# A vision-transformer block on eight cores: input transfers from two engines, and token tiles of three whole images

## The chip, the cores and the metric

The kernel runs as one program on all 8 cores of a Trainium2 chip. Each core works on 8 of the 64 images by itself; nothing is exchanged between cores. A core has five engines with programs of their own: TensorE (PE, with its weight loads as PEld), VectorE (DVE), ScalarE (ACT), GpSimd (POOL) and SyncE (SP). They meet at semaphores. Transfers are issued by an engine's queue and carried out by 16 DMA engines of the core. The metric is the device time in microseconds (us) of the slowest core, lower is better.

## The reference

The input is 64 images of 96 x 96 x 3 in float32. Three stages follow one another.

```
patches = 16x16x3 patches of each image                  # 36 tokens per image, 768 values each
h  = patches @ W_proj.T + b_proj + pos_emb               # 36 x 256 per image; pos_emb is the same for each image
a  = attention(layernorm(h))                             # 16 heads of 16; per head and pair of tokens:
                                                         #   sim = q.k / 4 / (|temperature| + 0.1)
                                                         #   w = sigmoid(sum over 5 f of alpha*sin(2 pi sim/f + phi))
                                                         #   w is divided by its row sum; out = w @ v, then Wo, bo
h  = h + (layernorm(a) * gamma + beta)
h  = h + ffn(layernorm(h))                               # W_exp (256 -> 1024), butterfly of 10 stages, gelu,
                                                         #   butterfly of 10 stages, W_con (1024 -> 256)
```

The position embedding has 36 rows of 256, one for each patch place, and repeats for every image.

## The kernel before, in words

A core has 8 x 36 = 288 tokens. They are held in tiles with tokens as partitions: `TT = 96` tokens each, `NT = 3` tiles (L31, L32). 96 is two images and two thirds, so the three tiles hold different stretches of the repeated position embedding, and `pos` is an array of 3 x 256 per partition.

**Loads.** SyncE issues 20 transfers in a fixed order (L277 to L296), each with a semaphore `loaded[name]`: the token weights in two halves (`tok_a`, `tok_b`), the patches of the three tiles (`x0`, `x1`, `x2`, already transposed in memory), small constants, `proj` (b_proj, one row of 1 KB read once for each partition) and `pos`, the factors of the butterflies (`up_low`, `up_high`, `down_high`, `down_low`), and the weights `w_exp`, `wqk`, `w_con`, `wvo`. In memory's names these are `w_tok`, `xT`, `small`, `row_proj`, `pos`, `f_...`, `w_exp`, `w_attn`, `w_con`.

**Token stage.** PE multiplies each tile's patches with the token weights in 6 products (`tokens`, L334; the profile shows each float32 product as two instructions). GpSimd adds `proj` to `pos` once for each tile (L810). VectorE adds that to the product (`token_tile`, L854), and takes statistics; GpSimd takes the power -0.5 of the variance (L752); VectorE normalises (`normed`, L875). PE turns each tile to features as partitions (`ln_turn`, L345), and ScalarE copies the result into `xnT0` (L599).

**Butterfly matrices.** The ten stages of each butterfly are turned into two block-diagonal factors (low and high half), which are then multiplied into W_exp or W_con. The factors grow from the loaded numbers in five steps (`grow`, on VectorE L893 for up_low and down_high, on GpSimd L759 for up_high and down_low) and are then placed into zeroed matrices (`place_matrices`, on ScalarE L644 for up_low and down_high, on VectorE L905 for up_high and down_low). In VectorE's program the five growths of up_low stand between the statistics of the first tile and its normalisation. PE's folds with up_low and `w_exp` (`fold_up_low`, L460) follow the turns of tiles 0 and 1; the result goes through memory and back, issued by SyncE.

**Attention.** When `xnT0` is complete, GpSimd copies it apart (`x_main`, `x_rest`, L818, L825), then waits for `up_high` and `down_low` and grows both in turns (L830), and then computes arguments of the sine. PE meanwhile projects k and q and computes scores. VectorE drains k, places up_high and down_low, and begins the sine chain of 10 rounds (`fraction`, writing `n`, L916), in which GpSimd, VectorE and ScalarE hand on to one another. Values, output projection, second normalisation and the feed-forward network follow.

The order of the work on each engine is the order in which its program is written; there is no scheduler. PE's results go through six PSUM banks in a fixed rotation.

## Time and profile before

| | |
|---|---|
| time, median of 3 runs | 115.55 us (115.24 to 116.27) |
| profiled execution, span of its slowest core (core 2) | 123.5 us; the page gives no time beside the span |
| spans of the 8 cores in it | 110.9 to 123.5 us |
| PE busy, slowest core | 98.0 us, 79% |
| VectorE / ScalarE / GpSimd busy | 53.9 / 49.1 / 47.1 us |
| moved by DMA | 11.30 MB, mean 92 GB/s over the span |

The page shows the slowest core of one execution. A busy PE is not PE at its peak, as its instructions are pipelined, and the clock it was granted in a stretch (PEclk) is given as a share of full speed. A query can be put to each core. An idle time shown as `[6.11 <-DMA pos<-in_pos]` behind an instruction says that its engine stood idle for 6.11 us before it and what ended that.

### The profile page before, as it was taken

To read this page: it belongs to the slowest core of one execution; us is meant where nothing else is said; L and a number is where in the kernel's file an instruction comes from. 1 tells how busy PE (TensorE), PEld (TensorE's weight loads), DVE (VectorE), ACT (ScalarE), POOL (GpSimd) and SP (SyncE) were. 2 spreads that over 40 slices of the span, in tenths; PEclk is the share of its full clock that TensorE was granted. 3 is DMA by queue.
4 is the path that set the end of the run, shared out by engine and by line. 5 is a ranking of instruction groups with operands and counts; after the bars stand their busy time and mean duration, and the time that the engine had idled before them with its cause. 6 is when DMAs were issued, how large, how long until landed. Compare 5 with 4: busy or idle time off the path is not lost.

```text
span 123.5 us, 1989 instructions; the slowest of 8 cores (110.9 to 123.5 us)
## 1 busy us (share of the span) xinstructions
PE 98.0 (79%) x568; PEld 71.2 (58%) x568; DVE 53.9 (44%) x154; ACT 49.1 (40%) x98; POOL 47.1 (38%) x74
## 2 busy tenths in 40 slices
PE   2879169999840699980099999999799997999990
PEld 3756046866620588950055474555479796677770
DVE  5015174455099666899869330112129533000002
ACT  0000008688901977799997621010000240622210
POOL 7930441153894999999699000000002200000000
PEclk9999955999998559996555555555555569999999
DMA  3997999979926800945500000000000010000002
GB/s 24 256 231 144 288 325 362 229 128 307 167 61 168 173 0 0 223 122 142 197 3 0 0 0 0 0 0 0 0 5 0 1 1 0 0 0 8 0 0 96
DMA packets 6544, 11.30 MB, mean 92 GB/s; under 512 B 1669, under 2 KB 5030, under 8 KB 6022
## 3 DMA queue, kind: packets, MB, share of 16 engines
q1 hardware_dynamic: 6534, 11.18, 37.0%
q8 instruction: 5, 0.08, 0.3%
q14 instruction: 5, 0.04, 0.1%
HBM read 8.78 MB, written 2.40 MB: 91 GB/s over the span
## 4 chain that ended last, share of the span: by engine, by line
PE 46%; DMA 15%; SPq 9%; issue 9%; DVE 9%; ACT 5%; POOL 4%; DVEq 0%; POOLq 0%; ACTq 0%
DMA f_down_low<-in_down_low 15%; SPq L275 9%; PE bank L417 8%; PE bank L422 8%; PE bank L499 6%; PE bank L506 6%; PE bank L492 6%; PE bank L446 5%; DVE acc L931 3%; PE bank L485 3%; PE bank L332 2%; PE bank L458 2%; ACT v_main L597 2%; POOL n L799 2%; DVE diag_up_high L849 1%
## 5 line engine op out<-in xcount | busy, mean ns | idle before, releaser
L791 POOL TENSOR_SCALAR u<-s,inv_freq,turns 128x288 f32<-128x288 f32 (+1 forms) x20 | 17.9, 904 | 1.5 <-DVE n L916 1.5
L417 PE MATMUL bank<-v_main,acc 128*36 128x68 f32 x64 | 10.7, 323 | 6.7 <-ACT v_main L597 6.7
L341 PE MATMUL bank<-w_tok,xT 128*96 128x256 f32 x36 | 11.0, 469 | 5.4 <-DMA xT<-in_x 5.2
L417 PEld LDWEIGHTS bank<-v_main,acc 128*36 128x36 f32 x64 | 6.7, 166 | 13.2 <-issue 13.2
L757 POOL TENSOR_TENSOR rstd<-var,half_pow 96x3 f32<-96x3 f32 x2 | 1.7, 862 | 28.8 <-DVE var L873 28.8
L931 DVE SCALAR_TENSOR_TENSOR acc<-n,small,acc 128x288 f32<-128x288 f32 (+1 forms) x24 | 11.7, 541 | 0.8 <-ACT n L638 0.6
L341 PEld LDWEIGHTS bank<-w_tok,xT 128*96 128x96 f32 x36 | 6.9, 201 | 8.9 <-issue 6.3
L470 PE MATMUL bank<-w_con,diag_down_high 128*128 128x256 f32 x16 | 6.3, 562 | 5.8 <-ACT s L597 5.8
L422 PE MATMUL bank<-v_rest,acc 32*36 32x136 f32 x32 | 10.6, 433 | 0.0
L638 ACT ACTIVATE n<-n 128x648 f32<-128x648 f32 x10 | 7.5, 747 | 7.7 <-DVE n L916 7.7
L916 DVE SCALAR_TENSOR_TENSOR n<-n,u 128x648 f32<-128x648 f32 x10 | 8.4, 844 | 4.3 <-POOL n L799 4.2
L499 PE MATMUL bank<-xnT,w_up 128*128 128x288 f32 x32 | 8.8, 408 | 0.9 <-DVE xnT L849 0.9
L506 PE MATMUL bank<-gT,w_down 128*128 128x288 f32 x32 | 8.8, 408 | 0.1
L470 PEld LDWEIGHTS bank<-w_con,diag_down_high 128*128 128x128 f32 x16 | 4.5, 297 | 7.2 <-issue 6.2
L799 POOL TENSOR_SCALAR n<-u 128x648 f32<-128x648 f32 x10 | 7.5, 752 | 2.9 <-DVE acc L931 1.1
L597 ACT ACT_TABLE_LOAD x1 | 1.3, 1283 | 18.3 <-DVE grown_up_low L902 18.3
L458 PE MATMUL bank<-diag_down_low 128*128 128x128 f32 x40 | 6.6, 336 | 2.2 <-POOL diag_down_low L802 2.2
L1112 DVE TENSOR_TENSOR u<-bank,hT 128x288 f32<-128x288 f32 x2 | 0.9, 458 | 16.0 <-PE bank L506 15.9
L458 PEld LDWEIGHTS bank<-diag_down_low 128*128 128x128 f32 x40 | 6.4, 253 | 2.1 <-issue 2.1
L492 PE MATMUL bank<-w_con,diag_down_low 128*128 128x256 f32 x16 | 7.5, 653 | 0.0
L499 PEld LDWEIGHTS bank<-xnT,w_up 128*128 128x128 f32 x32 | 6.0, 190 | 2.6 <-issue 1.1
L506 PEld LDWEIGHTS bank<-gT,w_down 128*128 128x128 f32 x32 | 6.0, 190 | 2.1 <-issue 0.5
(110 smaller groups left out, 167.8 us busy)
## 6 DMA issues: line engine op xcount, KB each, us to landing
w_exp<-in_w_exp SPq DMA_DIRECT2D x1, 1028.0 KB, 15.1
up_scratch<-half_up SPq DMA_DIRECT2D x1, 1028.0 KB, 9.9
w_exp<-up_scratch SPq DMA_DIRECT2D x4, 257.0 KB, 4.7
w_attn<-in_w_attn SPq DMA_DIRECT2D x2, 512.0 KB, 17.1
w_con<-in_w_con SPq DMA_DIRECT2D x1, 1024.0 KB, 15.3
down_scratch<-half_down SPq DMA_DIRECT2D x4, 256.0 KB, 4.0
w_con<-down_scratch SPq DMA_DIRECT2D x1, 1024.0 KB, 5.5
xT<-in_x SPq DMA_DIRECT2D x3, 288.0 KB, 6.9
```

The source lines that it names most:

```text
L275: sp.dma_start(dst, src).then_inc(loaded[name], 16)
L341: ins = pe.matmul(b[0:TT, 0:E], xT[:, tt, k, :], w_tok[:, k, :], start=(k == 0), stop=(k == KC - 1))
L417: pe.matmul(out, acc[:, hg, par * MAIN + img * TOK:par * MAIN + (img + 1) * TOK], v_main[:, img, 2 * hg + par, :].rearrange("p (h w) -> p ...
L422: ins = pe.matmul(b[rows, c0:c0 + HPG * VW], acc[band, hg, q0:q0 + TOK], v_rest[band, quad, hg].rearrange("p h w -> p (h w)"), start=False ...
L458: pe.matmul(held[1][:, E:E + P], matrix("down_low", 0), matrix("down_low", 1), start=True, stop=True)
L470: ins = pe.matmul(b[:, j * E:(j + 1) * E], matrix("down_high", 2 * c + j), w_con[:, 2 * c + j, :], start=True, stop=True)
L492: ins = pe.matmul(b[:, j * E:(j + 1) * E], matrix("down_low", 2 * c + j), w_con[:, 2 * c + j, :], start=True, stop=True)
L499: ins = pe.matmul(b[:, 0:TOKENS], w_up[:, k, m * P:(m + 1) * P], xnT1[:, k, :], start=(k == 0), stop=(k == EC - 1))
L506: ins = pe.matmul(held[ek][:, 0:TOKENS], w_down[:, m, ek * P:(ek + 1) * P], gT[:, m, :], start=(m == 0), stop=(m == NB - 1))
L791: pool.tensor_scalar(u[:, c % 2, columns], s[:, hg, columns], inv_freq[:, f:f + 1], turns[:, at:at + 1], ALU.mult, ALU.add).then_inc(u_oth ...
L799: pool.tensor_scalar(n[:, c % NBUF, :], u[:, c % 2, :], 1.0, ROUND, ALU.mult, ALU.add).then_inc(rounded, 1)
L931: ins = dve.scalar_tensor_tensor(out=dst, in0=src, scalar=al, in1=dst, op0=ALU.mult, op1=ALU.add)
```

## The change

Two things are done.

First, the 20 input transfers are divided. SyncE issues 8 (x0, tok_b, x2, w_exp, wqk, w_con, up_high, gamma), and ScalarE issues 12 at the start of its program (tok_a, x1, small, pos, proj, up_low, down_high, wvo, bv, down_low, beta, bo).

Second, the token tiles are of 108, 108 and 72 tokens, three, three and two whole images. Each tile then begins at the first patch of an image, so one array of 108 x 256 positions serves all three; it is loaded and added to `proj` once. Every operation on a token tile takes the rows of its tile (`rows_of`, `token_range`). The patches of all tiles lie in one array. Since the last tile has fewer rows and some operations read all tiles together, GpSimd sets the last tile's means and variances to 1 at the start (`mv`), and VectorE's `mean` waits for that.

SyncE's issues before, from the sixth transfer on (ahead of them: both halves of w_tok, x0, small, x1); L275 is the helper that issues, and the names are destination and source:

```order
L275 DMA row_proj<-in_rows 96x256
L275 DMA pos<-in_pos 96x768
L275 DMA f_up_low<-in_up_low 128x496
L275 DMA xT<-in_x 128x576
L275 DMA w_exp<-in_w_exp 128x2056
L275 DMA w_attn<-in_w_attn 128x1024
L275 DMA f_down_high<-in_down_high 128x496
L275 DMA w_con<-in_w_con 128x2048
L275 DMA w_attn<-in_w_attn 128x1024
L275 DMA row_bv<-in_rows 128x256
L275 DMA f_up_high<-in_up_high 128x496
L275 DMA f_down_low<-in_down_low 128x496
```

SyncE's issues now, from the first:

```order
L286 DMA xT<-in_x 128x648
L286 DMA w_tok<-in_w_tok 128x768
L286 DMA xT<-in_x 128x432
L286 DMA w_exp<-in_w_exp 128x2056
L286 DMA w_attn<-in_w_attn 128x1024
L286 DMA w_con<-in_w_con 128x2048
L286 DMA f_up_high<-in_up_high 128x496
L286 DMA row_gamma<-in_rows 108x256
L301 DMA up_scratch<-half_up 128x8x257 [waits bank_drained5,bank_drained0,bank_drained1,bank_drained2,bank_drained3,bank_drained4]
```

w_exp is now SyncE's fourth and f_up_high its seventh, where there were nine and fifteen ahead of them.

ScalarE's program now, from its second transfer (the first is a half of w_tok) up to its first computing instruction:

```order
L595 DMA xT<-in_x 128x648
L595 DMA small<-in_small 128x223
L595 DMA pos<-in_pos 108x256
L595 DMA row_proj<-in_rows 108x256
L595 DMA f_up_low<-in_up_low 128x496
L595 DMA f_down_high<-in_down_high 128x496
L595 DMA w_attn<-in_w_attn 128x1024
L595 DMA row_bv<-in_rows 128x256
L595 DMA f_down_low<-in_down_low 128x496
L595 DMA row_beta<-in_rows 108x256
L595 DMA row_bo<-in_rows 1x256
L598 ACTIVATE diag_up_low<-grown_up_low 32x8x32 [waits diag_cleared,up_low_grow_step]
```

So pos, row_proj and f_up_low are the fourth to sixth of this queue, f_down_low the tenth. The first computing instruction is the same as before, now behind twelve issues.

GpSimd before, after the zeroed matrices, with the waits of each instruction:

```order
L803 MEMSET ones_row 1x96
L804 MEMSET half_pow 96x3
L805 MEMSET v_main 128x2176
L806 MEMSET v_rest 128x544
L748 TENSOR_TENSOR pos<-pos,row_proj 96x256 [waits pos_loaded,proj_loaded]
L748 TENSOR_TENSOR pos<-pos,row_proj 96x256 x2
L752 TENSOR_TENSOR rstd<-var,half_pow 96x1 [waits pool_init,var0_ready]
L752 TENSOR_TENSOR rstd<-var,half_pow 96x1 [waits var0_ready] x2
L818 TENSOR_SCALAR x_main<-xnT 128x512 [waits bank_drained3,bank_drained4,bank_drained5]
```

GpSimd now:

```order
L817 MEMSET ones_row 1x108
L818 MEMSET half_pow 108x3
L819 MEMSET mv 108x3x2
L820 MEMSET v_main 128x2176
L821 MEMSET v_rest 128x544
L761 TENSOR_TENSOR pos<-pos,row_proj 108x256 [waits pos_loaded,proj_loaded]
L765 TENSOR_TENSOR rstd<-var,half_pow 108x1 [waits pool_init,var0_ready]
L765 TENSOR_TENSOR rstd<-var,half_pow 108x1 [waits var0_ready]
L765 TENSOR_TENSOR rstd<-var,half_pow 72x1 [waits var0_ready]
```

The positions take one addition, and a memset of `mv` has come in. The rest keeps its place.

```diff
-TT = 96
-NT = TOKENS // TT
+TT = 3 * TOK
+TILES = [(a, min(TT, TOKENS - a)) for a in range(0, TOKENS, TT)]
+NT = len(TILES)
...
-        pos = sb("pos", TT, NT, E)
+        pos = sb("pos", TT, E)
...
-        xT = sb("xT", P, NT, KC, TT)
+        xT = sb("xT", P, KC * TOKENS)
...
+        def token_range(tt):
+            return slice(TILES[tt][0], TILES[tt][0] + TILES[tt][1])
+
+        def rows_of(tt):
+            return slice(0, TILES[tt][1])
+
+        def patches(tt):
+            at, rows = TILES[tt]
+            return slice(KC * at, KC * (at + rows))
+
         def o_tile(tt):
-            return held[tt // 2][0:TT, (tt % 2) * E:(tt % 2 + 1) * E]
+            return held[tt // 2][rows_of(tt), (tt % 2) * E:(tt % 2 + 1) * E]
...
-            load("tok_a", w_tok[:, 0:KC // 2, :], t["w_tok"][:, 0:KC // 2, :])
-            load("x0", xT[:, 0], t["x"][0])
+            load("x0", xT[:, patches(0)], t["x"][:, patches(0)])
             load("tok_b", w_tok[:, KC // 2:, :], t["w_tok"][:, KC // 2:, :])
-            load("small", small[:, :], t["small"])
-            load("x1", xT[:, 1], t["x"][1])
-            load("proj", row_proj[:, :], t["rows"][0].partition_broadcast(TT))
-            load("pos", pos[:, :, :], t["pos"])
-            load("up_low", factors["up_low"][:, :], t["up_low"])
-            load("x2", xT[:, 2], t["x"][2])
+            load("x2", xT[:, patches(2)], t["x"][:, patches(2)])
             load("w_exp", w_exp[:, :, :], t["w_exp"])
             load("wqk", w_attn[:, 0:2], t["w_attn"][:, 0:2])
-            load("down_high", factors["down_high"][:, :], t["down_high"])
             load("w_con", w_con[:, :, :], t["w_con"])
-            load("wvo", w_attn[:, 2:4], t["w_attn"][:, 2:4])
-            load("bv", row_bv[:, :], t["rows"][3].partition_broadcast(P))
             load("up_high", factors["up_high"][:, :], t["up_high"])
-            load("down_low", factors["down_low"][:, :], t["down_low"])
-            load("beta", row_beta[:, :], t["rows"][2].partition_broadcast(TT))
-            load("bo", row_bo[:, :], t["rows"][4:5, :])
             load("gamma", row_gamma[:, :], t["rows"][1].partition_broadcast(TT))
...
+                x = xT[:, patches(tt)].rearrange("p (k c) -> p k c", k=KC)
                 for k in range(KC):
                     if k == KC // 2:
                         pe.wait_ge(loaded["tok_b"], 16)
-                    ins = pe.matmul(b[0:TT, 0:E], xT[:, tt, k, :], w_tok[:, k, :],
+                    ins = pe.matmul(b[rows_of(tt), 0:E], x[:, k, :], w_tok[:, k, :],
                                     start=(k == 0), stop=(k == KC - 1))
...
-                    ins = flip(b[:, k * TT:(k + 1) * TT], xn[:, tt, k * P:(k + 1) * P], TT)
+                    ins = flip(b[:, k * TT:k * TT + TILES[tt][1]], xn[rows_of(tt), tt, k * P:(k + 1) * P], TILES[tt][1])
...
+            def load(name, dst, src):
+                act.dma_start(dst, src).then_inc(loaded[name], 16)
+
...
+            load("tok_a", w_tok[:, 0:KC // 2, :], t["w_tok"][:, 0:KC // 2, :])
+            load("x1", xT[:, patches(1)], t["x"][:, patches(1)])
+            load("small", small[:, :], t["small"])
+            load("pos", pos[:, :], t["pos"])
+            load("proj", row_proj[:, :], t["rows"][0].partition_broadcast(TT))
+            load("up_low", factors["up_low"][:, :], t["up_low"])
+            load("down_high", factors["down_high"][:, :], t["down_high"])
+            load("wvo", w_attn[:, 2:4], t["w_attn"][:, 2:4])
+            load("bv", row_bv[:, :], t["rows"][3].partition_broadcast(P))
+            load("down_low", factors["down_low"][:, :], t["down_low"])
+            load("beta", row_beta[:, :], t["rows"][2].partition_broadcast(TT))
+            load("bo", row_bo[:, :], t["rows"][4:5, :])
             place_matrices("up_low")
...
+            pool.memset(mv[:, :, NT - 1, :], 1.0).then_inc(pool_init, 1)
...
             pool.wait_ge(loaded["pos"], 16)
             pool.wait_ge(loaded["proj"], 16)
-            for tt in range(NT):
-                add_row(pos[:, tt, :], pos[:, tt, :], row_proj[:, :], pos_ready)
-            pool.wait_ge(pool_init, 2)
+            add_row(pos[:, :], pos[:, :], row_proj[:, :], pos_ready)
+            pool.wait_ge(pool_init, 3)
...
-                dve.wait_ge(pos_ready, tt + 1)
-                drain(dve.tensor_tensor(h0[:, tt, :], b[0:TT, 0:E], pos[:, tt, :], ALU.add), "tok", tt)
+                dve.wait_ge(pos_ready, 1)
+                rows = rows_of(tt)
+                drain(dve.tensor_tensor(h0[rows, tt, :], b[rows, 0:E], pos[rows, :], ALU.add), "tok", tt)
...
                 dve.wait_ge(stats_ready[w], tt + 1)
-                dve.bn_aggr(mv[:, w, tt, :], stats[:, w, tt, :]).then_inc(mv_ready[w], 1)
+                dve.wait_ge(pool_init, 3)
+                dve.bn_aggr(mv[rows_of(tt), w, tt, :], stats[rows_of(tt), w, tt, :]).then_inc(mv_ready[w], 1)
...
-        "pos": np.tile(i["L0_tok_pos_emb"], (IMGS, 1)).reshape(NT, TT, E).transpose(1, 0, 2),
+        "pos": np.tile(i["L0_tok_pos_emb"], (TT // TOK, 1)),
...
     x = i["x"].reshape(CORES, IMGS, GRID, PATCH, GRID, PATCH * CH).transpose(0, 3, 5, 1, 2, 4)
-    x = x.reshape(CORES, KC, P, NT, TT).transpose(0, 3, 2, 1, 4)
+    x = x.reshape(CORES, KC, P, TOKENS).transpose(0, 2, 1, 3)
+    x = np.concatenate([x[:, :, :, at:at + rows].reshape(CORES, P, KC * rows) for at, rows in TILES], 2)
```

## Rows read from the trace of the kernel before

**Rows 1.** Cores: us from first to last instruction, mean granted TensorE clock.

```profile
core 0: 110.9 us, clock 0.892
core 1: 112.2 us, clock 0.878
core 2: 123.5 us, clock 0.765
...
core 4: 112.5 us, clock 0.848
```

**Rows 2.** Chain of waits, core 4: start us, us, what.

```profile
12.54 18.58 DMA f_down_low<-in_down_low
...
38.80 0.85 DVE n L916
```

**Rows 3.** Timeline, core 4, GpSimd: start us, us, engine, line, operation, idle before.

```profile
13.27 2.08 POOL L748 TENSOR_TENSOR pos<-pos,row_proj 96x256 f32<-96x256 f32 x3 [6.11 <-DMA pos<-in_pos]
...
25.05 1.67 POOL L825 TENSOR_SCALAR x_rest<-xnT 128x64 f32<-128x64 f32 x8
30.83 0.21 POOL L765 TENSOR_SCALAR grown_up_high<-f_up_high 128x16 f32<-128x16 f32 x1 [4.11 <-DMA f_up_high<-in_up_high]
31.26 0.20 POOL L765 TENSOR_SCALAR grown_down_low<-f_down_low 128x16 f32<-128x16 f32 x1 [0.22 <-DMA f_down_low<-in_down_low]
```

**Rows 4.** Timeline, GpSimd's first growths: core 1 (first two rows), core 0 (last).

```profile
30.39 0.20 POOL L765 TENSOR_SCALAR grown_up_high<-f_up_high 128x16 f32<-128x16 f32 x1 [1.60 <-DMA f_up_high<-in_up_high]
30.91 0.20 POOL L765 TENSOR_SCALAR grown_down_low<-f_down_low 128x16 f32<-128x16 f32 x1 [0.32 <-DMA f_down_low<-in_down_low]
...
29.27 0.20 POOL L765 TENSOR_SCALAR grown_down_low<-f_down_low 128x16 f32<-128x16 f32 x1 [0.26 <-DMA f_down_low<-in_down_low]
```

**Rows 5.** Timeline, VectorE's first n: core 1, then core 0.

```profile
38.45 1.58 DVE L916 SCALAR_TENSOR_TENSOR n<-n,u 128x648 f32<-128x648 f32 x2
...
36.25 0.92 DVE L916 SCALAR_TENSOR_TENSOR n<-n,u 128x648 f32<-128x648 f32 x1
```

**Rows 6.** Timeline, core 4, VectorE: the start of growing up_low.

```profile
14.96 0.42 DVE L849 COPY grown_up_low<-f_up_low 128x16 f32<-128x16 f32 x1
```

**Rows 7.** Timeline, core 4, ScalarE: its first work.

```profile
17.42 1.28 ACT L597 ACT_TABLE_LOAD   x1 [17.42 <-DVE grown_up_low L902]
```

**Rows 8.** Timeline, core 4, PE: third token tile, first folds.

```profile
15.61 4.49 PE L341 MATMUL bank<-w_tok,xT 128*96 128x256 f32 x12 [2.91 <-DMA xT<-in_x]
...
20.68 2.85 PE L463 MATMUL bank<-w_exp,diag_up_low 128*128 128x257 f32 x12
```

**Rows 9.** Timeline, core 4, SyncE's queue: issue start us, us.

```profile
3.86 0.42 SPq L275 DMA_DIRECT2D pos<-in_pos  x1
4.32 0.43 SPq L275 DMA_DIRECT2D f_up_low<-in_up_low  x1
...
5.48 0.99 SPq L275 DMA_DIRECT2D w_exp<-in_w_exp  x1
...
14.63 0.45 SPq L275 DMA_DIRECT2D row_gamma<-in_rows  x1
```

**Rows 10.** DMA, core 4: transfer, queue, count, KB each, us from issue to landing.

```profile
w_exp<-in_w_exp SPq DMA_DIRECT2D x1, 1028.0 KB, 14.2
...
pos<-in_pos SPq DMA_DIRECT2D x1, 288.0 KB, 9.2
...
f_up_low<-in_up_low SPq DMA_DIRECT2D x1, 248.0 KB, 9.3
```

**Rows 11.** Windows, core 4: busy us by engine, PEclk, DMA share, GB/s.

```profile
9.00:12.00 3.00, 2.50 (x12) 1.65 (x11) 1.66 (x18) 0.00 (x0) 0.00 (x0) 1.00 0.69 170
...
18.00:21.00 3.00, 2.84 (x13) 1.94 (x13) 1.78 (x6) 2.81 (x7) 0.56 (x1) 0.82 0.99 354
```

**Rows 12.** Timeline, core 0, PE: the first folds.

```profile
21.00 4.53 PE L463 MATMUL bank<-w_exp,diag_up_low 128*128 128x257 f32 x12
```

More of the change, by code:

```diff
@@ L439, in out_bias_row @@
                 for tt in range(NT):
-                    pe.matmul(o_tile(tt), ones_row[:, :], row_bo[:, :], start=(tt != 1), stop=False,
+                    pe.matmul(o_tile(tt), ones_row[:, rows_of(tt)], row_bo[:, :], start=(tt != 1), stop=False,
                               skip_group_check=True)
@@ L751, in inv_std @@
                 pool.wait_ge(var_ready[w], tt + 1)
-                pool.tensor_tensor(rstd[:, w, tt:tt + 1], var[:, w, tt:tt + 1], half_pow[:, 0:1], ALU.pow)\
+                pool.tensor_tensor(rstd[rows_of(tt), w, tt:tt + 1], var[rows_of(tt), w, tt:tt + 1], half_pow[rows_of(tt), 0:1],
+                                   ALU.pow)\
                     .then_inc(rstd_ready[w], 1)
@@ L880, in normed @@
                     wait_filled(dve, "lnT", 0, tt)
-                dve.tensor_scalar(xn[:, tt, :], src[:, tt, :], mv[:, w, tt, 0:1], rstd[:, w, tt:tt + 1],
+                rows = rows_of(tt)
+                dve.tensor_scalar(xn[rows, tt, :], src[rows, tt, :], mv[rows, w, tt, 0:1], rstd[rows, w, tt:tt + 1],
                                   ALU.subtract, ALU.mult).then_inc(xn_ready[which], 1)
@@ L1005, in out_stats @@
                 dve.wait_ge(o_summed, min(2 * (tt // 2) + 2, NT))
-                dve.bn_stats(stats[:, 1, tt, :], o_tile(tt)).then_inc(stats_ready[1], 1)
+                dve.bn_stats(stats[rows_of(tt), 1, tt, :], o_tile(tt)).then_inc(stats_ready[1], 1)
             def centred(tt):
                 dve.wait_ge(mv_ready[1], tt + 1)
-                dve.scalar_tensor_tensor(out=oc[:, tt, :], in0=o_tile(tt), scalar=mv[:, 1, tt, 0:1],
-                                         in1=row_gamma[:, :], op0=ALU.subtract, op1=ALU.mult).then_inc(oc_ready, 1)
+                rows = rows_of(tt)
+                dve.scalar_tensor_tensor(out=oc[rows, tt, :], in0=o_tile(tt), scalar=mv[rows, 1, tt, 0:1],
+                                         in1=row_gamma[rows, :], op0=ALU.subtract, op1=ALU.mult).then_inc(oc_ready, 1)
             def residual(tt):
@@ L1017, in residual @@
                 dve.wait_ge(hb_ready, tt + 1)
-                dve.scalar_tensor_tensor(out=h1[:, tt, :], in0=oc[:, tt, :], scalar=rstd[:, 1, tt:tt + 1],
-                                         in1=hb[:, tt, :], op0=ALU.mult, op1=ALU.add).then_inc(h1_ready, 1)
+                rows = rows_of(tt)
+                dve.scalar_tensor_tensor(out=h1[rows, tt, :], in0=oc[rows, tt, :], scalar=rstd[rows, 1, tt:tt + 1],
+                                         in1=hb[rows, tt, :], op0=ALU.mult, op1=ALU.add).then_inc(h1_ready, 1)
             def residual_stats(tt):
                 dve.wait_ge(h1_ready, tt + 1)
-                dve.bn_stats(stats[:, 2, tt, :], h1[:, tt, :]).then_inc(stats_ready[2], 1)
+                dve.bn_stats(stats[rows_of(tt), 2, tt, :], h1[rows_of(tt), tt, :]).then_inc(stats_ready[2], 1)
             def constants():
```

19 lines of the change are left out of this document (10 added, 9 removed).

## The prediction

> **What bounds the kernel now.** I read the list of cores first. The profiled execution is shown by its core 2 with a span of 123.5 us, while core 0 needs 110.9 and core 4 needs 112.5 [rows 1]. The page gives no time of its own for that execution beside the span. Core 2 has a low mean clock (0.765, against 0.848 to 0.892 on cores 0, 1 and 4), so some 11 us of its span are clock and not order of work. The timed runs lie at 115.24 to 116.27 with a median of 115.55. That fits an execution whose longest core is one like core 4, with about 3 us around its span. I make the sum on core 4, the longest of the undisturbed ones, and carry differences to the median: 115.55 - 112.5 = 3.05 us are added to a span.
>
> Second, the chain of waits of core 4. It doesn't begin with compute: it is the SP queue issuing transfers, then 18.58 us of one transfer, f_down_low, which lands at 31.12, and then GpSimd growing matrices, VectorE placing them, and the first n of the sine chain at 38.80 [rows 2]. From 38.80 the span has 73.7 us left. In that part the change touches only tile heights (below).
>
> Third, the timeline of GpSimd, the engine that waits there. It has finished x_rest at 25.05 + 1.67 = 26.72, then sits idle 4.11 us for f_up_high and another 0.22 for f_down_low [rows 3]. On core 1 the same two waits are 1.60 and 0.32, on core 0 there is none for the first and 0.26 for the second [rows 4]. So the landing of the last factors ends last on cores 1 and 4, and on core 0 it is compute. First n on the three: 36.25, 38.45, 38.80 [rows 2, 5]. What remains is 110.9 - 36.25 = 74.65, 112.2 - 38.45 = 73.75 and 73.7: nearly equal, so the difference at the first n is the difference of the spans.
>
> Fourth, the start. GpSimd adds proj to pos at 13.27 after waiting 6.11 us for pos [rows 3]; VectorE, past the first tile's sum and statistics, begins to grow up_low at 14.96 [rows 6]. ScalarE waits 17.42 us for that growth before it does anything [rows 7], and the fold on PE begins at 20.68 [rows 8]. The positions and up_low thus start everything that computes, while w_exp, issued at 5.48, has landed after 14.2 us, at 19.7 [rows 9, 10].
>
> **The change, part by part.**
>
> *Bytes.* By the sizes in [rows 10], and the shapes for those not shown, the 17 transfers up to f_down_low carry 6323.5 KB. They take from about 2.0 us to 31.12, which is 217 KB/us. All 20 carry 6516.5 KB; afterwards 6372.5, since pos shrinks from 288 to 108 and the three broadcast rows grow from 96 to 108 each. Those 144 KB are 0.7 us at that pace.
>
> *Two queues.* SP now carries x0, w_tok's second half, x2, w_exp, wqk, w_con, up_high, gamma (3844 KB); ScalarE carries the other twelve (2528.5 KB). For the wait of GpSimd to vanish on core 4, up_high must be there by 26.7. It lands after 3736 KB of SP's queue and by then all of ScalarE's too, so 6264.5 KB in 24.7 us: 254 KB/us, 17% over today's mean. Is there room? In the window 18 to 21 us the one queue moved 354 GB/s (346 KB/us), in the window 9 to 12 only 170 (166 KB/us) with the DMA engines busy 0.69 [rows 11]. [...] I take it that 254 is reached. Then the two waits of [rows 3] go, 4.33 us on core 4, 1.92 on core 1, 0.26 on core 0. The spans become 108.2, 110.3 and 110.65: core 0 is now the longest and the gain is 112.5 - 110.65 = 1.85 us. What is late next is GpSimd's x_rest, so the token stage.
> The Trainium skill says in "DMA: Bandwidth & Descriptors", section "Issuing engines are not separate DMA queues", that transfers issued from several engines run on the same 16 DMA engines and interleave, and that this saves the issue time only. By that rule the pace stays 217 and the term is 0; it is rival one.
>
> *The start.* I take the queues to share by bytes. proj is fifth on ScalarE: 1035.5 KB there and as many on SP, 2071; up_low is sixth, 2567 KB. Bounds of the pace: today's 1839.5 KB up to pos in 3.86 + 9.2 - 2.0 = 11.1 us, 166 KB/us [rows 9, 10], and the 254 from above. The positions are then complete at 14.5 or 10.2 (now 13.1), up_low is there at 17.5 or 12.1 (now 4.32 + 9.3 = 13.6). VectorE's program has the growth ahead of the first normalised tile, so up_low decides: its start moves from 14.96 to between 17.5 and 12.1. I take the middle pace, 210, nearest to the mean of all windows: 14.2, a gain of 0.7 us that goes through fold, projections and x_rest one for one. Both ends stay for the range: +2.5 and -2.8.
>
> *Work that goes.* GpSimd adds the positions once and not three times: 2.08 us for three [rows 3], so 1.4 go. They are hidden: the first addition is all that tile 0 needs, and GpSimd idles behind them. Zero. If the cover were gone it would cost nothing either, since it is a removal. The new memset of mv is one small GpSimd instruction ahead of pos, in the 6.11 us of idle; VectorE's means wait for it but it is over before 7 us. Zero.
>
> *Tile heights.* Three tiles stay, now of 108, 108 and 72 rows. Instructions on VectorE are as many as before, with the same 256 columns, and none gets a longer row. On PE the token products stay 18 with 256 columns. x0 is 36 KB larger, 0.2 us at 217 KB/us; x1's products wait for nothing that pos doesn't cover. x2 (216 KB) is third on its queue and comes some 4 us sooner; on core 4 its products took 4.49 us at a low clock and ended at 20.10, still 0.6 ahead of the fold [rows 8], so this is worth nothing there. PE will idle longer before the fold, and the fold may run at the low clock: 4.53 us on core 0 against 2.85 on core 4 for the same twelve rows [rows 8, 12]. Core 0 pays that already, and it is the core on which the sum ends.
>
> *Issue on ScalarE.* Twelve issues stand ahead of its first work. SP's twenty ended at 14.63 + 0.45 [rows 9]; ScalarE's first work comes after 17.4. Zero, with 2.3 us of cover.
>
> *Sum:* 112.5 - 1.85 - 0.7 = 109.95, plus 3.05: **113.0 us**, 2.2% faster.
>
> **Rivals.**
>
> *One, same: the pace stays.* up_high then lands at 2.0 + 6264.5/217 = 30.9 against 30.7 now, so core 4 keeps its wait. The start is late by up to 2.5 us at 166 KB/us, which core 4 hides in its 4.11 us of wait, but core 0 doesn't: 110.9 + 2.5 = 113.4. The time is 115.7 to 116.4, say 116.0. For it speaks that the DMA engines are already busy 0.99 of the time in one of the two windows [rows 11]; against it the other window, where they are not and move half as much. Chance 0.17.
>
> *Two, slower: the queues take turns.* If the DMA engines give each queue a turn per transfer or per row and not per byte, the rows of w_exp (8.2 KB) and w_con (8 KB) stand between the short ones of ScalarE's queue. pos then comes with w_exp, proj with wqk, and up_low with w_con: 4771.5 KB have to move before up_low. At 254 KB/us that is 20.8 us, 5.8 after today's start of the growth; core 0, with no wait to hide it in, gets 110.9 + 5.8 = 116.7, so 119.8 us. At 217 it would be 9.0 and 123. It decides from the point where up_low lands after 16.8 us (14.96 plus the 1.85 of the first term), a pace below 322 KB/us. For it speaks that the short, urgent transfers and the 8 KB rows are now on different queues; against it, that no trace here has two queues in it, and that overlap would also raise the pace. Chance 0.25.
> In the Trainium skill, "DMA: Bandwidth & Descriptors", section "Queues, rings and completion order", each DMA engine goes round robin between the queues packet by packet, not byte by byte. No row here can show that yet; by it this rival would hold.
>
> *Three: the clock.* A core whose low-clock stretch doesn't end costs up to 11 us [rows 1]. Moving the start moves where PE is idle. I give 0.06 to a change of more than 3 us either way from this.
>
> **How the numbers follow.** Forecast 0.52, rival one 0.17, rival two 0.25, clock 0.06. The forecast's own bounds: 110.65 - 2.8 + 3.05 = 110.9 below, and 115.0 above, if the start gains nothing and half of the first term comes. The range 110.6 to 118.0 holds the forecast, rival one, and the part of rival two in which the pace rises past 254; what is left out is the rest of rival two, some 0.16, and a little below. Over 1% (1.2 us, about what the measurement can tell) faster: the forecast and a small part of rival two with the clock, 0.57. Within 1%: 0.18. Slower: 0.25.
>
> **What would show it.** Right: GpSimd's first growth of up_high with no wait on its transfer on cores 1 and 4, first n at 34 to 36 us on all cores, GB/s over 260 from 9 to 24 us, GpSimd's pos addition at about 12. Wrong by rival one: up_high lands at 30 to 31 as before. Wrong by rival two: VectorE waits for f_up_low after the first tile's statistics, w_exp lands before proj, and PE's fold starts after 22. The sum also fails if ScalarE's first activation is late because its queue is still issuing, and if the remainder behind the first n, 73.7 to 74.7 us, is not what it was.

## The result, and the profile after

The changed kernel takes 124.60 us (124.48 to 125.09), the kernel before 115.91 beside it (115.24, 115.55, 116.27 and 126.26). The ratio is 1.075, 95% interval 1.068 to 1.082: slower by 7.5%, where 113.0 and a range up to 118.0 had been forecast. Executions in which cores are granted a lower clock, whatever the kernel, are left out of the ratios below, and e9 and e11 to e16, which have too few others, are read by landings and by the spans of their full-clock cores (mean clock 0.86 or more; the kernel before has a median of 112.7 to 112.8 us by that count). The profiled execution took 124.62 us. Its cores, by span and mean granted clock (compare [rows 1]):

```profile
core 0: 120.9 us, clock 0.831
core 1: 120.7 us, clock 0.859
...
core 6: 122.9 us, clock 0.833
```

All eight are long (119.4 to 122.9) at much the same clock (0.831 to 0.859), so this is order of work. Core 6 is the longest. Its chain of waits (start us, us, what):

```profile
3.90 22.21 DMA f_up_low<-in_up_low
31.81 5.07 PE bank L461 x12
```

The chain of before ran through the landing of f_down_low at 31.12 [rows 2]. Now it starts with one transfer, f_up_low, from its issue at 3.90 to its landing at 26.1. The timelines of VectorE (four rows), GpSimd (two), ScalarE and PE on core 6:

```profile
24.38 0.42 DVE L872 TENSOR_TENSOR h<-bank,pos 108x256 f32<-108x256 f32 x1 [8.90 <-POOL pos L761]
...
26.21 0.17 DVE L863 COPY grown_up_low<-f_up_low 128x16 f32<-128x16 f32 x1 [0.87 <-DMA f_up_low<-in_up_low]
...
44.93 2.19 DVE L863 COPY diag_down_low<-grown_down_low 32x256 f32<-32x256 f32 x4
47.15 1.09 DVE L934 SCALAR_TENSOR_TENSOR n<-n,u 128x648 f32<-128x648 f32 x1
...
23.56 0.72 POOL L761 TENSOR_TENSOR pos<-pos,row_proj 108x256 f32<-108x256 f32 x1 [16.34 <-DMA row_proj<-in_rows]
...
39.92 0.41 POOL L779 TENSOR_SCALAR grown_up_high<-f_up_high 128x16 f32<-128x16 f32 x1
...
28.13 1.28 ACT L598 ACT_TABLE_LOAD   x1 [28.13 <-DVE grown_up_low L920]
...
31.60 5.27 PE L461 MATMUL bank<-w_exp,diag_up_low 128*128 128x257 f32 x12
```

Row by row against before: the addition to pos starts at 23.56, not 13.27 [rows 3], and it waits for proj; the growth of up_low starts at 26.21, not 14.96 [rows 6]; ScalarE works from 28.13, not 17.42 [rows 7]; the fold starts at 31.60, not 20.68, and its first twelve instructions take 5.27 us (4.03 to 5.38 over the cores), not 2.85 [rows 8]. PE is idle from about 18 us, and from 21 to 37 us its granted clock is near half, 1.2 GHz, as the page shows (core 6, 40 slices of 3.07 us, in tenths):

```profile
PE   2947940001899983799940079999997987999990
...
PEclk9999996555559999679995555557999999999999
```

GpSimd's first growth has no wait for a transfer any more (4.11 in [rows 3]), but comes at 39.92. The first n is at 47.15, not 38.80 [rows 2]. The transfers that decide, on the same core (KB each, us from issue to landing):

```profile
w_exp<-in_w_exp SPq DMA_DIRECT2D x1, 1028.0 KB, 14.0
...
w_con<-in_w_con SPq DMA_DIRECT2D x1, 1024.0 KB, 21.2
...
f_up_low<-in_up_low ACTq DMA_DIRECT2D x1, 248.0 KB, 22.2
```

w_exp, wanted last, lands at 16.4 us; proj comes after it, up_low 0.7 us behind w_con (25.4). It took 22.2 us for 248 KB against 9.3 [rows 10]. Those are the signs of rival two. One thing differs from it: proj is nearly as late as up_low. VectorE stood idle 6.06 to 8.96 us for the addition to pos, and behind that at most 1.09 us for up_low (not at all on cores 4 and 7). The windows of core 4 (compare [rows 11]) show the pace:

```profile
9.00:12.00 3.00, 2.51 (x12) 2.07 (x13) 0.00 (x0) 0.00 (x0) 0.00 (x0) 1.00 1.04 317
15.00:18.00 3.00, 1.19 (x6) 0.52 (x4) 1.23 (x15) 0.00 (x0) 0.00 (x0) 1.00 1.01 217
18.00:21.00 3.00, 0.00 (x0) 0.00 (x0) 0.00 (x0) 0.00 (x0) 0.00 (x0) 0.66 0.94 257
```

The thin stretch of 170 GB/s at 9 to 12 us has gone from there, and come back later. Summed from the trace's transfer records, in the mean of the cores, 3.37 MB have landed by 15 us (2.86 before), but 5.77 by 25 us (5.78 before). The pace was not raised; the large rows were only moved to the front.

### The profile page after: what moved, and what is told of

The parts are those of the page before. It is cut to its first block, busy times and chain, and to the rows that moved or that the text cites. A ratio compares the mean times of both kernels' runs of the same rounds, so it can differ in the third digit from the quotient of the medians.

```text
span 122.9 us, 1997 instructions; the slowest of 8 cores (119.4 to 122.9 us)
## 1 busy us (share of the span) xinstructions
PE 87.1 (71%) x568; PEld 64.3 (52%) x568; DVE 53.8 (44%) x154; ACT 49.3 (40%) x98; POOL 46.1 (37%) x73
## 4 chain that ended last, share of the span: by engine, by line
PE 45%; DMA 18%; issue 11%; DVE 10%; POOL 6%; ACT 6%; ACTq 2%; DVEq 1%; POOLq 0%
DMA f_up_low<-in_up_low 18%; PE bank L497 7%; PE bank L415 6%; PE bank L504 6%; PE bank L420 6%; PE bank L461 5%; PE bank L354 3%; DVE acc L949 3%; PE bank L490 3%; POOL u L805 3%; POOL n L813 2%; ACT v_main L598 2%; PE bank L456 2%; ACTq L595 2%; PE bank L329 2%
## 5 line engine op out<-in xcount | busy, mean ns | idle before, releaser
L805 POOL TENSOR_SCALAR u<-s,inv_freq,turns 128x288 f32<-128x288 f32 (+1 forms) x20 | 18.1, 914 | 1.3 <-ACT s L598 1.3
L415 PE MATMUL bank<-v_main,acc 128*36 128x68 f32 x64 | 8.7, 276 | 8.5 <-ACT v_main L598 8.5
L949 DVE SCALAR_TENSOR_TENSOR acc<-n,small,acc 128x288 f32<-128x288 f32 (+1 forms) x24 | 12.4, 567 | 1.2 <-ACT n L639 1.1
L415 PEld LDWEIGHTS bank<-v_main,acc 128*36 128x36 f32 x64 | 5.5, 139 | 13.7 <-issue 13.6
L329 PE MATMUL bank<-small,xn 108*128 108x108 f32 (+1 forms) x12 | 2.5, 299 | 14.0 <-DVE xn L899 14.0
L771 POOL TENSOR_TENSOR rstd<-var,half_pow 108x3 f32<-108x3 f32 x2 | 1.7, 866 | 22.3 <-DVE var L890 22.3
L339 PE MATMUL bank<-w_tok,xT 128*108 128x256 f32 (+1 forms) x36 | 8.2, 382 | 2.5 <-DMA w_tok<-in_w_tok 2.5
L329 PEld LDWEIGHTS bank<-small,xn 108*128 108x128 f32 (+1 forms) x12 | 1.6, 169 | 15.2 <-issue 14.8
L420 PE MATMUL bank<-v_rest,acc 32*36 32x136 f32 x32 | 8.6, 361 | 0.0
L339 PEld LDWEIGHTS bank<-w_tok,xT 128*108 128x108 f32 (+1 forms) x36 | 5.7, 163 | 4.9 <-issue 3.2
L1132 DVE TENSOR_TENSOR u<-bank,hT 128x288 f32<-128x288 f32 x2 | 0.9, 458 | 16.0 <-PE bank L504 15.9
L468 PE MATMUL bank<-w_con,diag_down_high 128*128 128x256 f32 x16 | 5.6, 516 | 2.9 <-ACT s L598 2.9
```

The source lines that it names most:

```text
L329: return pe.transpose(out, in_, ident[0:rows, 0:rows])
L339: ins = pe.matmul(b[rows_of(tt), 0:E], x[:, k, :], w_tok[:, k, :], start=(k == 0), stop=(k == KC - 1))
L415: pe.matmul(out, acc[:, hg, par * MAIN + img * TOK:par * MAIN + (img + 1) * TOK], v_main[:, img, 2 * hg + par, :].rearrange("p (h w) -> p ...
L420: ins = pe.matmul(b[rows, c0:c0 + HPG * VW], acc[band, hg, q0:q0 + TOK], v_rest[band, quad, hg].rearrange("p h w -> p (h w)"), start=False ...
L805: pool.tensor_scalar(u[:, c % 2, columns], s[:, hg, columns], inv_freq[:, f:f + 1], turns[:, at:at + 1], ALU.mult, ALU.add).then_inc(u_oth ...
L949: ins = dve.scalar_tensor_tensor(out=dst, in0=src, scalar=al, in1=dst, op0=ALU.mult, op1=ALU.add)
```

## The experiments

Theory A: each DMA engine serves the two queues in turns row by row, whatever a row's size. Theory B, formed later: reads of one address by all partitions hold the DMA engines. "Growth" below is VectorE's first growth of up_low, with the range over the eight cores of the profiled execution.

| kernel | queues, tiles | ratio to before [95%] | growth, us | first n, us |
|---|---|---|---|---|
| before | 1, 96 | | 14.6 to 15.8 | 36.3 to 38.8 |
| changed | 2, 108 | 1.075 [1.068, 1.082] | 24.0 to 26.4 | 44.1 to 47.2 |
| e1 | 1, 108 | 1.001 [0.995, 1.007] | 16.1 to 18.1 | 37.9 to 40.4 |
| e2 | 2, 96 | 1.065 [1.057, 1.072] | 21.5 to 25.5 | 42.6 to 47.0 |
| e3 | 2, 108, w_exp held | 1.021 [1.012, 1.030] | 16.1 to 19.0 | 37.3 to 41.7 |
| e4 | 2, 108, aligned | 1.002 [0.995, 1.010] | 16.2 to 19.7 | 37.4 to 39.4 |
| e5 | 1, 96 + 12 | 0.999 [0.996, 1.003] | 15.3 to 16.2 | 37.8 to 40.2 |
| e6 | 2, w_exp in 1 KB rows | 1.036 [1.027, 1.046] | 18.3 to 20.1 | 39.7 to 43.5 |
| e7 | e6 with 96 + 12 | 1.038 [1.032, 1.045] | 17.4 to 20.2 | 40.2 to 43.5 |
| e8 | changed with 96 + 12 | 1.066 [1.058, 1.073] | 22.4 to 25.6 | 43.3 to 45.9 |
| e17 | 1, 96, own rows | 0.970 [0.963, 0.976] | 13.1 to 14.4 | 34.0 to 35.4 |
| e18 | 1, 96 + 12, own rows | 0.969 [0.962, 0.976] | 13.0 to 13.8 | 33.6 to 34.6 |

**The two parts apart.** e1 is the changed kernel with all loads issued by SyncE in before's order; e2 is before with the loads divided as in the change:

```diff
-            load("proj", row_proj[:, :], t["rows"][0].partition_broadcast(TT))
-            load("pos", pos[:, :, :], t["pos"])
-            load("up_low", factors["up_low"][:, :], t["up_low"])
...
         def _(act):
+            def load(name, dst, src):
+                act.dma_start(dst, src).then_inc(loaded[name], 16)
...
+            load("pos", pos[:, :, :], t["pos"])
+            load("proj", row_proj[:, :], t["rows"][0].partition_broadcast(TT))
+            load("up_low", factors["up_low"][:, :], t["up_low"])
```

> The token tiles of 108, 108 and 72 rows with one array of positions, but all 20 input transfers on SyncE's queue in the order of the kernel before. Theory T (the queues take turns, so the short rows on ScalarE's queue wait behind the 8 KB rows of SyncE's; the tiles cost nothing): pos, now 108 KB, lands at about 12.3 us where it landed at 13.1, f_up_low at about 13, and the time is 114.5 to 115.6, not slower than before. Rival R1 (the tiles themselves cost: transfers to 108 partitions, taller tiles): 118 or more, with a late landing of pos or longer token work in the trace. Rival R2 (both parts are slow together only): like T.

> The tiles of 96 rows and 288 KB of positions of the kernel before, but the transfers divided over the two queues and ordered as in the changed kernel. Theory T: pos and row_proj land with or behind w_exp and wqk, at 20 to 24 us, and f_up_low at 24 to 27; the time is 124 to 126. Rival R1: 115 to 117, as the tiles are the cause. Rival R2: between, 118 to 121.

e2 has 6.5 of the 7.5%, e1 nothing that can be told. The loss is the queues'. e1 missed its expectation in two points: up_low landed at 15.4 to 17.6 us and not near 13, and the median of the executions in the ratio is 116.4 us, above 115.6.

**Is it the lateness of up_low?** e3 holds w_exp and what follows it on SyncE until up_low has landed (`sp.wait_ge(loaded["up_low"], 16)` ahead of it). e4 deals the transfers so that those wanted together stand beside each other: SyncE tok_a, tok_b, small, proj, x2, wqk, w_con, up_high, bv, gamma; ScalarE the rest, from x0, x1, pos, up_low on. e11 is the kernel before, one queue, with a single line moved:

```diff
-            load("up_low", factors["up_low"][:, :], t["up_low"])
...
             load("w_con", w_con[:, :, :], t["w_con"])
+            load("up_low", factors["up_low"][:, :], t["up_low"])
```

> The changed kernel, but SyncE waits until f_up_low has landed before it issues w_exp, wqk, w_con, up_high and gamma. So nothing with rows of 4 KB or more from SyncE's queue competes with the short transfers. Theory T: row_proj lands by 11 us and f_up_low by 13, first n about as before, but w_exp then lands only at about 17 to 20; the time is 114 to 117.5. Rival R3 (it is not turn-taking: the short transfers are slow by themselves on ScalarE's queue, as they are broadcasts or go to 108 partitions): row_proj still lands after 18 us and the time stays above 121.

> The changed kernel with both queues, but divided so that the transfers due together stand at the same place of both: SyncE tok_a, tok_b, small, proj, x2, wqk, w_con, up_high, bv, gamma; ScalarE x0, x1, pos, up_low, w_exp, down_high, wvo, down_low, beta, bo. Theory T: with turns per transfer or per row, proj and f_up_low are fourth in both queues and have 1990 KB ahead, so they land at 11 to 13 us, f_up_high and f_down_low at 28 to 30; the time is 113.5 to 115.5. Rival R4 (two queues on the same DMA engines are slow in any order): 119 or more.

> The kernel before, one queue, with the transfer of up_low moved behind w_con and nothing else changed: it should land near 25, about where the changed kernel has it. If the lateness of up_low alone makes the changed kernel slow, VectorE stands behind the first tile's statistics until then, the first fold starts near 30 (20.3 to 22.3 before, 29.4 to 31.6 changed), and the time is 122 to 125. If proj's lateness or the two queues themselves matter as well, it stays below 121.

e3 brings up_low back to 15.4 to 17.8 us, and now PE waits for w_exp (22 to 26): most of the loss goes. Its ratio rests on executions at 118.4 and 118.8 us, and two more took 121.1, so it missed the expected 117.5. e4 takes the loss away with the same two queues (116.9 us in the median, where up to 115.5 was expected, so no gain). e11 is the clearest. Its core 1, VectorE, PE, and VectorE's first n:

```profile
24.29 0.17 DVE L849 COPY grown_up_low<-f_up_low 128x16 f32<-128x16 f32 x1 [8.95 <-DMA f_up_low<-in_up_low]
...
29.85 5.40 PE L463 MATMUL bank<-w_exp,diag_up_low 128*128 128x257 f32 x12
...
45.88 0.92 DVE L916 SCALAR_TENSOR_TENSOR n<-n,u 128x648 f32<-128x648 f32 x1
```

and three of its four cores with the higher clocks:

```profile
core 0: 121.3 us, clock 0.859
core 1: 121.3 us, clock 0.843
...
core 7: 119.5 us, clock 0.871
```

proj and pos were early there (the addition at 12.8 to 14.5), there was one queue, and yet first n (44.7 to 46.9) and spans are those of the changed kernel. So a late up_low is enough for the whole loss. In the changed kernel it is not alone: proj keeps VectorE from reaching the growth until at most 1.09 us before it starts, so an earlier up_low alone, with all else in place, would have given back no more than that. The slow fold is there in e11 too: PE had been idle, and the first twelve instructions took 5.40 us.

**What is a turn?** e6 brings w_exp in as eight rows of 1028 B per partition, and PE's fold reads it there; the other loads are the changed kernel's. e8 and e7 are the changed kernel and e6 with proj and pos each loaded as 96 and 12 rows.

```diff
+        w_exp_in = sb("w_exp_in", P, NB, E + 8)
...
-            load("w_exp", w_exp[:, :, :], t["w_exp"])
+            load("w_exp", w_exp_in[:, :, 0:E + 1], t["w_exp"])
```

> The changed kernel, with w_exp loaded into a buffer of its own whose blocks are apart, so that the same bytes arrive as eight rows of 1028 B per partition and no longer one of 8224. Theory A (each DMA engine takes the two queues in turns row by row, whatever a row's size): up_low is the sixth row of ScalarE's queue and now stands beside SyncE's third row of w_exp, not beside w_con; with some 2.55 MB ahead it lands near 14 (24.0 to 26.1 in the changed kernel), while w_exp's last row stands beside ScalarE's eleventh and lands near 23; the first fold at 22 to 24 (29.4 to 31.6), the time 116 to 119. Rival (a turn is a whole transfer, or a queue is served by what it has outstanding): w_exp lands at 15 to 17 and up_low at 24 to 26 as in the changed kernel, the time 124 to 125.

> The changed kernel with proj and pos loaded as 96 and 12 rows and nothing else. This gives ScalarE's queue two rows more ahead of up_low on some DMA engines. By theory A of the turns (row by row) up_low still stands beside w_con and lands at 25 to 27, the time within 1 us of the changed kernel's 124.6; proj lands at 18 to 21, as in e2 with its 96 rows, if the 108 rows were what held it to 23.5.

> As e6, with proj and pos loaded as 96 and 12 rows. If the 108 rows cost nothing: as e6 within 0.5%. If they leave four DMA engines ahead: pos, proj and up_low land up to 1 us sooner than in e6, the time up to 1 us below e6's.

The landings on core 1 of e6:

```profile
w_exp_in<-in_w_exp SPq DMA_DIRECT2D x1, 1028.0 KB, 24.8
...
f_up_low<-in_up_low ACTq DMA_DIRECT2D x1, 248.0 KB, 15.0
```

Same bytes, same place in the queue, other row size: w_exp lands some 10 us later (23.7 to 28.3; 15.0 on core 1 of the changed kernel), up_low some 6 us sooner (18.2 to 20.0). So a turn is neither a transfer nor a share of bytes. Rows started by SyncE's and by ScalarE's queue on core 1, counted in the transfer records in stretches of 2 us:

```
from us           8        10       12      14      16       18
changed kernel    132/135  84/69    74/82   62/58   34/38    36/41
e6                171/167  230/200  79/72   88/80   146/129  174/147
```

In the changed kernel one row of 8 KB goes for each row of 1 or 2 KB, at equal counts. In e6 the counts stay nearly equal up to 16 us, then lean to SyncE's, by 1.5 at 20 to 22 us (184/120); why is open. The Trainium skill ("DMA: Bandwidth & Descriptors", section "Queues, rings and completion order") has each DMA engine go round robin between the queues packet by packet, with a packet of about 9 to 17 descriptors typical. The round robin agrees. In these counts a turn looks like one row, or little more. In e6 packets of 16 rows of w_exp against the 8 rows that a transfer of 128 partitions has on one of 16 engines would have made them 2 to 1. Turns of eight rows on both sides would not, but a row of 8 KB takes 0.5 us in the mean, so the counts of half a microsecond would swing; on core 0 of the changed kernel they are 13/12, 14/14, 18/16 and 14/13 from 9.5 us on. No record says which engine carried a row, so this is the nearest that the trace comes. The time of e6 was a miss, 120.9 against 116 to 119 expected: up_low came at 18 to 20 us and not at 14. The pace is part of it (2.69 MB by 15 us, 4.03 by 20), but not all: 3410 to 3910 KB had landed when up_low was complete, not 2.55 MB. A transfer is complete with the last of its parts, and up_low's first four of 16 were there at 10.9 to 13.8 us; "The tiles" below says why. e7 gained nothing that can be told over e6. e8 stayed within 1 us of the changed kernel as expected, with up_low at 22.3 to 25.5 us, a little sooner than the 25 to 27.

**The pace.** In each kernel so far there is a stretch in which the DMA engines are busy and little arrives, and it stands where proj is read: all partitions read the same kilobyte (`partition_broadcast`). Before has a second one where bv is read. e12, e12b and e17 are one kernel: before, with the rows laid out in memory once for each partition.

```diff
-            load("proj", row_proj[:, :], t["rows"][0].partition_broadcast(TT))
+            load("proj", row_proj[:, :], t["rows"][0, 0:TT])
...
-        "rows": np.stack([i["L0_tok_b_proj"], attn["gamma"], attn["beta"], attn["bv"][v_cols], attn["bo"]]),
+        "rows": np.stack([i["L0_tok_b_proj"], attn["gamma"], attn["beta"], attn["bv"][v_cols], attn["bo"]])[:, None, :].repeat(P, 1),
```

bv, beta, gamma and bo alike.

> The kernel before, with each of the four broadcast rows (proj, bv, beta, gamma) laid out in memory once for every partition, so that each partition reads its own kilobyte and not all the same one. The same bytes land in the same order. Theory B (the DMA engines lose time on reads of one address by all partitions: core 1 has 46 KB landing in the microsecond after 9 and 85 in the one after 25, and its rows of 1 KB take up to 18 times those of an undisturbed stretch): the dips go, pos lands 1 us sooner, up_high and down_low 1 to 3 us sooner, the first n by 37.3 on the slow cores, and the time is 1 to 2 us below before. Rival (the dips are the shared memory's, or belong to the stretch and not to the address): landings within 0.5 us and the time within 1%.

> The kernel before with the broadcast rows laid out once for each partition, as e12, again for a ratio. Theory B (reads of one address by all partitions hold the DMA engines): 2 to 3 us below before, 112.5 to 114, ratio 0.975 to 0.985. Rival (e12's undisturbed cores flatter it): within 1%.

> The kernel of e12 and e12b once more. By the undisturbed cores of those runs (median span 109.3 to 109.7 against 112.8 before) 112.3 to 113.5, ratio 0.97 to 0.98. If theory B were wrong and those cores a choice of the lucky ones: within 1% of before.

e12 and e12b: growth from 13.0, full-clock cores at a median of 109.7 and 109.3 us. e17: 112.28 us against 115.80, medians of the 4 and 10 executions in its ratio. Core 1 of e17 in two windows (busy us by engine, PEclk, DMA share, GB/s):

```profile
9.00:11.00 2.00, 1.33 (x7) 0.77 (x6) 1.43 (x16) 0.00 (x0) 0.00 (x0) 1.00 1.01 291
23.00:26.00 3.00, 3.00 (x14) 2.12 (x13) 0.11 (x1) 2.41 (x8) 1.61 (x7) 0.94 0.91 320
```

and the same two of core 1 of the kernel before:

```profile
9.00:11.00 2.00, 1.36 (x7) 0.80 (x6) 1.43 (x16) 0.00 (x0) 0.00 (x0) 1.00 0.92 114
23.00:26.00 3.00, 3.00 (x11) 2.31 (x10) 1.58 (x6) 1.39 (x4) 0.00 (x0) 0.57 0.78 111
```

114 becomes 291 GB/s and 111 becomes 320, with the same bytes in the same order. The rows of 1 KB took 153 ns each on that core in the mean and now take 51 (89 to 176 and 51 to 60 over the cores), at a median of 46 in both. In the mean of the cores 6.47 MB have landed by 25 us, not 5.78. On core 4 of e17 GpSimd:

```profile
12.00 2.08 POOL L748 TENSOR_TENSOR pos<-pos,row_proj 96x256 f32<-96x256 f32 x3 [4.82 <-DMA pos<-in_pos]
...
26.20 0.20 POOL L765 TENSOR_SCALAR grown_up_high<-f_up_high 128x16 f32<-128x16 f32 x1 [0.82 <-DMA f_up_high<-in_up_high]
```

The wait of 4.11 us that the change set out against [rows 3] is 0.82 (at most 1.27 on the other cores), with the order of before and one queue.

**Both together.**

> The changed kernel with the same layout of the rows. Theory B: the stretch from 15 to 21, in which core 1 of the changed kernel moves 91 to 214 KB in a microsecond, goes at 300 or more; w_con and with it up_low land 2 to 4 us sooner, near 22.5, and the time is 120 to 122.5. Since the turns row by row stay, it is still slower than before by 3% or more. Rival: up_low at 24 to 26 and 124 to 125 us.

> Tiles of three images and two queues, with the transfers dealt so that those beside each other in the two queues are wanted at the same time: SyncE tok_a, tok_b, x1, up_low, x2, w_exp, w_con, up_high, bv, gamma; ScalarE x0, small, proj, pos (96 and 12 rows each), down_high, wqk, wvo, down_low, beta, bo. Theory A (turns row by row): up_low, the fourth of its queue, lands at 12 to 14, x2 by 16, w_exp by 20, the first fold starts by 21.5, and up_high and down_low land at 28.5 to 30 with GpSimd waiting less than 1 us for them; the time is 114.5 to 116.5. Rival (two queues slow the small rows in themselves): up_low after 15, the time above 117.

> e12 with its transfers dealt to two queues in e9's plan, tiles of 96. If two queues raise the pace in themselves: more than the 6.5 MB of e12 landed by 25 us, up_high and down_low 1 us or more before e12's 25.2 to 27.9, and the time 0.5 to 1.5 us below e12b. If what e9 and the changed kernel gained at the end of the inputs came only from the order: the same bytes by 25 us and within 0.5 us of e12b.

> Both parts of the change, with the transfers dealt as in e9 and the rows laid out for each partition. If the parts add nothing to e12b: 112.5 to 114. If two queues gain in themselves: the lowest of all, 111.5 to 113. In either case the parts of the change can be had without its loss, and it stays below the kernel before.

e13 moved the growth to 20.2 to 24.2, 3.2 us sooner in the mean, and kept the turns; its fastest execution took 122.59, a little above the 120 to 122.5 expected. e9 had up_low at 13.5 to 15.9 us (12 to 14 expected), growth at 16.0 to 18.1, up_high and down_low at 27.6 to 29.5, and seven of its cores at 111.1 to 112.9 us in the profiled execution: about the kernel before. In e14 and e16 the bytes landed by 25 us are those of e12 (6.52 and 6.45 MB), and w_exp lands up to 22 us, so that PE waited for it on five cores of e14. Their full-clock cores have medians of 110.6 and 109.8 us, against 109.3 (e12b) and 108.7 (e15) with one queue. These are few cores, but nothing speaks for a gain of two queues in themselves.

**The tiles.** e5 is e1 with proj and pos as 96 and 12 rows (shown for pos; GpSimd waits for both parts); e15 and e18 are one kernel, e5 with own rows.

```diff
-            load("pos", pos[:, :], t["pos"])
+            load("pos", pos[0:96, :], t["pos"][0:96, :])
+            load("pos", pos[96:TT, :], t["pos"][96:TT, :])
```

> Tiles of three images, one queue, as in e1, but proj and pos are each loaded as two transfers, of 96 and of 12 rows, instead of one of 108. Theory A (a transfer of 108 partitions is dealt to 12 of the 16 DMA engines, so the other four run ahead into x2 and w_exp while the twelve are late): every engine again gets six or seven rows, w_exp's rows begin after 12 us as in before (9.5 to 10.7 in e1), the addition to pos starts by 13.5 (14.4 to 16.4 in e1), up_low is there by 14.5 (15.4 to 17.6), the first fold by 21, and the time is 0.5 to 1.5 us below before's, since the positions are fewer bytes. Rival (the 108 rows play no part; it is the larger x0 and x1): as e1, addition at 14.4 to 16.4, time within 1% of before.

> e12 with tiles of three images, proj and pos as 96 and 12 rows, one queue. The positions are 184 KB less and are summed once, which the prediction costed at nearly nothing: the addition starts at 11 to 12 as in e12, and the time is within 0.5 us of e12b. A rival: the products of the third tile come later, since the first two are larger, and the time is 0.5 to 1 us above.

> The kernel of e15 once more: tiles of three images, one queue, rows laid out for each partition. By its undisturbed cores (median 108.7) and its one undisturbed execution (112.01) 111.5 to 112.8, ratio 0.96 to 0.975, and 0.5 to 1 us below the kernel of e12, whose positions are 184 KB more.

The addition to pos on core 1 of e1, then of e5, which ran on another chip (the kernel before has it at 12.9 to 14.2):

```profile
16.39 0.72 POOL L761 TENSOR_TENSOR pos<-pos,row_proj 108x256 f32<-108x256 f32 x1 [9.18 <-DMA pos<-in_pos]
```

```profile
14.11 0.72 POOL L763 TENSOR_TENSOR pos<-pos,row_proj 108x256 f32<-108x256 f32 x1 [6.89 <-DMA pos<-in_pos]
```

So a transfer of 108 partitions came later than the same rows as 96 and 12, by 0.6 to 2.3 us at the addition, and w_exp's rows began at 9.5 to 10.7 us in e1, before the small ones were through (11.1 to 12.5 in e5). The Trainium skill ("DMA: Bandwidth & Descriptors", section "Why a DMA increments its semaphore by 16 and not by 1") spreads a transfer over the largest number up to 16 that divides its partitions: 12 for 108, 16 for 96. The trace agrees: the semaphore of a transfer of 96 or 128 partitions has 16 landing records, that of one of 108 has 12, behind a first one soon after its issue. Four engines thus have neither pos nor proj ahead of them, and it shows most in the changed kernel: of up_low's 16 records, four stand at 12.7 to 16.9 us, beside w_exp's, and twelve at 20.1 to 26.3, on all eight cores. In e2, with 96 rows, all 16 stand at 18.3 to 25.4, and the addition comes at 18.1 to 21.4, not 21.4 to 24.0. The last part decides, so the time hardly gains (e2 1.065, e8 1.066, against 1.075, with intervals that overlap). The times of e1 and e5 overlap (1.001 and 0.999) though e5 was expected 0.5 to 1.5 us below before. GpSimd waits for up_high in both (its growth starts at 29.4 to 32.0 and 29.2 to 32.1 us), which can take up what the start gives. With own rows the tiles are worth nothing that can be told, 0.969 against 0.970, where 0.5 to 1 us was expected of e18.

## Why the prediction was wrong, step by step

**The reading of before was right.** Two things set the end, the landing of the last factors and the growth of up_low; both were measured by moving them (e11 up, e17 down).

**The step that failed** is the sentence "I take the queues to share by bytes". They share by rows, one for one or nearly so. All that hangs on it fell: up_low was put at 14.2 with bounds of 12.1 and 17.5, and its growth began at 24.0 to 26.4. The bounds were made from two paces and one rule of sharing, so they bounded the wrong thing. The rival that named the other rule had a chance of 0.25, and the range ended at 118.0, below either of its prices. Its 24 us and 123 us at 217 KB/us came near for luck in part: it put 4771.5 KB ahead of up_low, and 5510 to 5870 KB had landed when up_low was complete, at a pace of 231 to 265 KB/us. Nothing in the prediction has the twelve engines of the 108-row transfers. That "up_low decides" holds narrowly: the positions, complete only with proj, held VectorE to within 1.09 us of the growth.

**"I take it that 254 is reached"** gave the gain of 1.85 us, and its landing came: up_high was there at 24.1 to 26.9 us (28.2 to 30.7 before), 24.4 on core 4 where 26.7 was asked. But it came by order, as up_high is seventh in its queue and had been sixteenth. By 26.7 us the changed kernel had moved 245 KB/us in the mean of the cores (233 to 257), and the kernel before 240, where 217 had been taken for today's pace: that is the mean up to 31.12 us, with a thinner end. No run shows that a second queue fills what one queue leaves free. The thin window of 170 GB/s is one in which rows of one kilobyte are read by all partitions (e17), and two queues with the same reads had the same 5.77 MB by 25 us. The two waits went, as forecast, but because GpSimd came 9 us later.

**The 3.05 us around a span** is really 1.68 in the median (1.50 to 1.91 over 192 executions). It had been taken as the difference between the median time and core 4 of another execution, so the sum of before had to come out. The longest core of before has 114.8 us in the median of the executions in the ratios, not core 4's 112.5; for the changed kernel 122.9 + 1.72 = 124.62.

**Rightly costed:** the single addition to pos, the memset and the tile heights at nothing (e5, e18; what 108-row transfers do is above), the issues on ScalarE (its first work waited for VectorE, not for its queue). The fold at the low clock was foreseen as possible at 4.53 us but costed at nothing, as core 0 paid it already; it took 4.03 to 5.38. Behind the first n 75.8 us remain on core 6 and 74.5 to 76.8 on the others, about 1 us more than the 73.7 to 74.7 forecast; e11 has 74.7 to 75.4 on its four cores with the higher clocks. Where that microsecond lies is open.

**Left open:** whether the reads of one kilobyte are held at the memory or on the way to it, and whether the other cores' reads play a part; and why other kernels with the broadcast reads have a lower pace still up to 20 us (3.82 MB in e3, 3.99 in e1 and 4.03 in e6, against 4.32 in the changed kernel and before).

## What to carry to other kernels

With two queues, count rows and not bytes: a transfer lands about when the other queue has had as many rows per DMA engine, so a small urgent transfer must not share its place with an 8 KB row that nobody wants yet. Count the engines as well: here 108 partitions used 12 of 16, and every transfer behind was complete only with the twelve that were late. Before asking for a second queue, look at stretches where the DMA share is near 1 and GB/s is low: here it was a broadcast read, and laying the rows out once per partition gave 3% for six changed lines. A bound made from two values of one quantity doesn't cover another rule for it.

## What the hardware showed that was not expected

- Two queues are served row by row: 62 rows of one to 58 of the other in 2 us, with rows of up to 8 KB against 1 and 2 KB.
- 96 to 128 reads of the same kilobyte make each 1.7 to 3 times as dear in the mean (153 against 51 ns on core 1, 89 against 53 on core 6; single ones up to 2.3 us), and in that stretch the core moves 114 and not 291 GB/s.
- A transfer of 108 partitions has 12 landing records, one of 96 or 128 has 16. In the changed kernel, where up_low stands behind two of 108, four of its 16 parts were there at 12.7 to 16.9 us and the other twelve at 20.1 to 26.3.
- The kernel of e17, at 0.970 [0.963, 0.976], and that of e18, at 0.969, beat both kernels of this study. e18 keeps the tiles of three images; neither has a second queue.
